# The attention normaliser as four 64x64 matmuls on four tiles of the array

### What is the reference?

```python
xn = layernorm(x)                                   # x: 16 x 2048 x 1024
q, k, v = heads(xn@Wq.T+bq), heads(xn@Wk.T+bk), heads(xn@Wv.T+bv)   # 16 heads of 64
q, k = fmap(q), fmap(k)                             # where(x > 0, x + 1, exp(x))
kv = einsum('bhnd,bhnm->bhdm', k, v)
k_sum = k.sum(axis=2)
normalizer = maximum(einsum('bhnd,bhd->bhn', q, k_sum), 1e-6)[..., None]
out = einsum('bhnd,bhdm->bhnm', q, kv) / normalizer
y = x + merge(out) @ Wo.T + bo + ffn(xn)            # ffn: 8 binary trees of 255 nodes
```

### What does the change do?

`s_kb` becomes dense: 64 columns for two heads, one in the upper and one in the lower 64 partitions. The zeroing of it by GpSimd goes, and one VectorE copy in place of two fills it. `norm` issues four matmuls of 64 rows by 64 columns instead of two of 128 by 128, each on its own tile of the array. The first two write their own halves of the first PSUM bank; the last two write the second bank with the halves exchanged. The logarithm, one instruction of 128x1024 before, becomes three: one of 128x512 and two of 64x512, which put the exchanged halves right. `norm` now waits for the features of both halves of the pair before its first matmul.

```diff
-        G.memset(s_kb[0], 0.0)
         G.memset(s_bd[0], 0.0).then_inc(g_zero, 1)
...
-        G.wait_ge(v_bd, 1)
         G.wait_ge(d_xt[0], 16 * TPB // 2)
-        G.memset(s_kb[1], 0.0)
         G.memset(s_bd[1], 0.0).then_inc(g_zero, 1)
...
-            S.activation(rn, pp[3], AF.Ln, bias=s_cns[:, 1:2]).then_inc(a_nl, 1)
+            S.activation(rn[:, 0:512], pp[3][:, 0:512], AF.Ln, bias=s_cns[:, 1:2])
+            S.activation(rn[0:64, 512:1024], pp[3][64:128, 512:1024], AF.Ln,
+                         bias=s_cns[64:128, 1:2])
+            S.activation(rn[64:128, 512:1024], pp[3][0:64, 512:1024], AF.Ln,
+                         bias=s_cns[0:64, 1:2]).then_inc(a_nl, 1)
             S.wait_ge(a_nl, k + 1)
             S.activation(rn, rn, AF.Exp, scale=-1.0).then_inc(a_rn, 1)
...
         def build_kb(b):
-            kb3 = s_kb[b].rearrange("p (j f) -> p j f", j=8)
             V.wait_ge(a_kvs, b + 1)
-            V.wait_ge(g_zero, b + 1)
-            V.tensor_copy(kb3[0:64, :, 0:64], kvs3[0:64, :, 64:65].broadcast_to([64, 8, 64]))
-            V.tensor_copy(kb3[64:128, :, 64:128],
-                          kvs3[64:128, :, 64:65].broadcast_to([64, 8, 64])).then_inc(v_kb, 1)
+            if b > 0:
+
+                V.wait_ge(v_bd, 1)
+            V.tensor_copy(s_kb[b][:, 0:512].rearrange("p (j f) -> p j f", j=8),
+                          kvs3[:, :, 64:65].broadcast_to([128, 8, 64])).then_inc(v_kb, 1)
 
         def build_bd(b):
             bd3 = s_bd[b].rearrange("p (j f) -> p j f", j=8)
+            V.wait_ge(g_zero, b + 1)
...
-            for h in range(2):
+            T.wait_ge(v_phi, 8 * g + 2 * pr + 2)
+
+            for h, r, c in ((0, 0, 0), (0, 64, 64), (1, 0, 64), (1, 64, 0)):
                 j = 2 * pr + h
-                T.wait_ge(v_phi, 8 * g + j + 1)
-                i = T.matmul(pp[3][:, 512 * h:512 * (h + 1)], s_kb[b][:, 128 * j:128 * (j + 1)],
-                             s_phi[:, 512 * j:512 * (j + 1)], start=True, stop=True)
+                i = T.matmul(pp[3][c:c + 64, 512 * h:512 * (h + 1)],
+                             s_kb[b][r:r + 64, 64 * j:64 * j + 64],
+                             s_phi[r:r + 64, 512 * j:512 * (j + 1)],
+                             start=True, stop=True, tile_position=(r, c))
             i.then_inc(t_n, 1)
```

### Where does the old version spend its time?

One profiled execution on the slowest core, in us unless ns is written; L12 is line 12 of the kernel. 1 busy time (PEld: TensorE's weight loads), 2 busy tenths in 40 slices (PEclk: granted clock), 3 DMA queues, 4 the chain that ended last, 5 costly groups with the idle time before them and its releaser, 6 DMA issues.

```text
span 973.5 us, 13552 instructions; the slowest of 8 cores (970.9 to 973.5 us)
## 1 busy us (share of the span) xinstructions
PE 946.2 (97%) x4912; PEld 433.6 (45%) x4912; DVE 485.0 (50%) x729; ACT 325.5 (33%) x450; POOL 17.2 (2%) x29
## 2 busy tenths in 40 slices
PE   2999999999999999999999999999999999999998
PEld 1444444444444444444444444444444444444443
DVE  4545556755468317714741671365157317614731
ACT  2254443444354107303510730274045107304510
POOL 3010000000010000000000000000000000000000
DMA  9859944434364130022012102700320130022011
GB/s 189 170 108 203 202 108 116 101 98 99 98 101 74 44 108 23 1 87 87 1 44 87 44 1 87 156 18 1 108 65 1 44 108 22 1 86 87 1 44 65
DMA packets 40337, 75.14 MB, mean 77 GB/s; under 512 B 19408, under 2 KB 19408, under 8 KB 40272
## 3 DMA queue, kind: packets, MB, share of 16 engines
q1 hardware_dynamic: 31312, 54.32, 18.4%
q0 software_dynamic: 8528, 18.88, 12.3%
q10 hardware_dynamic: 432, 1.08, 0.5%
HBM read 72.17 MB, written 16.78 MB: 91 GB/s over the span
## 4 chain that ended last, share of the span: by engine, by line
PE 95%; DMA 2%; DVE 1%; ACT 1%; issue 1%; ACTq 0%; DVEq 0%
PE p L835 23%; PE p L660 22%; PE p L800 22%; PE p L772 11%; PE p L824 11%; DMA s_wq<-x 2%; PE p L791 1%; PE p L813 1%; PE p L678 1%; PE p L650 1%; PE p L692 1%; ACT s_msk L406 0%; ACT s_msk L408 0%; DVE s_st L466 0%; ACT s_xnt L333 0%
## 5 line engine op out<-in xcount | busy, mean ns | idle before, releaser
L660 PE MATMUL p<-s_kvw,s_xnt 128*128 128x512 bf16 x1024 | 230.3, 382 | 5.5 <-ACT s_xnt L333 5.5
L800 PE MATMUL p<-s_xnt,s_win 128*128 128x512 bf16 x1024 | 231.4, 379 | 0.4 <-ACT s_wo L445 0.4
L835 PE MATMUL p<-s_kvw,s_msk 128*128 128x512 bf16 x1024 | 226.4, 379 | 0.0
L598 DVE TENSOR_TENSOR s_x<-p,s_x 128x1024 f32<-128x1024 f32 x31 | 38.0, 1224 | 244.4 <-PE p L835 244.4
L800 PEld LDWEIGHTS p<-s_xnt,s_win 128*128 128x128 bf16 x1024 | 100.1, 98 | 121.2 <-issue 0.8
L835 PEld LDWEIGHTS p<-s_kvw,s_msk 128*128 128x128 bf16 x1024 | 100.2, 98 | 120.8
L660 PEld LDWEIGHTS p<-s_kvw,s_xnt 128*128 128x128 bf16 x1024 | 99.4, 98 | 122.5 <-issue 9.4
L398 ACT ACTIVATE s_phi<-p,s_bcol 128x512 bf16<-128x512 f32 x64 | 43.8, 684 | 319.6 <-PE p L772 319.6
L824 PE MATMUL p<-s_wo,s_phi 128*128 128x512 bf16 x512 | 115.9, 379 | 0.0
L772 PE MATMUL p<-s_xnt,s_wq 128*128 128x512 bf16 x512 | 114.6, 379 | 0.0
L415 ACT ACTIVATE s_msk<-p,s_bcol 128x512 bf16<-128x512 f32 (+1 forms) x64 | 44.1, 689 | 103.5 <-DVE s_xn L573 102.0
(11 more groups left out here) (80 smaller groups left out, 478.9 us busy)
## 6 DMA issues: line engine op xcount, KB each, us to landing
s_x<-x SPq DMA_DIRECT2D x60, 512.0 KB, 4.0
y<-s_x SPq DMA_DIRECT2D x31, 512.0 KB, 2.8
s_wo<-wot POOLq DMA_DIRECT2D x2, 2048.0 KB, 21.0
s_win<-wint POOLq DMA_DIRECT2D x1, 4096.0 KB, 66.9
s_kvw<-woutt POOLq DMA_DIRECT2D x1, 4096.0 KB, 30.1
s_kvw<-wkt POOLq DMA_DIRECT2D x8, 256.0 KB, 18.9
s_kvw<-wvt POOLq DMA_DIRECT2D x8, 256.0 KB, 29.8
s_wq<-wqt POOLq DMA_DIRECT2D x1, 2048.0 KB, 37.3
```

Of the source, the lines that this page charges most:

```text
L660: i = T.matmul(pp[slot][:, 512 * half:512 * (half + 1)], s_xnt[g][:, 512 * c + 128 * q:512 * c + 128 * (q + 1)], s_w[:, 1024 * c + 512 * h ...
L800: i = T.matmul(pp[slot][:, 512 * ab:512 * (ab + 1)], s_win[:, 2048 * c + c0:2048 * c + c0 + 128], s_xnt[g][:, 512 * c:512 * (c + 1)], star ...
L835: i = T.matmul(pp[slot][:, 512 * half:512 * (half + 1)], s_msk[:, 512 * n + 128 * i_:512 * n + 128 * (i_ + 1)], s_wout[:, 1024 * n + 512 * ...
```

### How fast was the old version?

| what | value |
|---|---|
| median of 3 executions | 974.73 us (973.4 to 1004.05) |
| profiled execution | 974.59 us, span 973.5 us on the slowest core (970.9 to 973.5) |
| granted TensorE clock, all cores | 1.000 |
| PE (matmul) busy | 946.2 us, 97% |
| DVE (VectorE) busy | 485.0 us, 50% |
| ACT (ScalarE) busy | 325.5 us, 33% |
| chain that ended last | PE 95%, DMA 2%, DVE 1%, ACT 1%, issue 1% |
| the normaliser's matmuls (L791) | 64 of 128x128x512, 19.0 us busy |

### What did the forecast say?

PE, busy 97% of the span, was taken as the bound. Passes of 0.45 us against 0.43 add 0.5 us over 32 pairs, counted as nothing; ScalarE's growth and the dropped copies add none: 974.5 us, range 968.5 to 982.

### What happened to the run time?

The kernel needs nearly the same time, 0.43% more.

The kernel after takes 978.5 us (median; 978.08 to 978.92), the kernel before 974.26 us beside it: a ratio of 1.0043, 95% interval 1.0029 to 1.0056. It is slower by 4.2 us, a small loss, but clear of the noise.

The account below looks back on a forecast made before the run.

Parts of the forecast that it names:

- row halves of the array that don't overlap: Rival, normaliser's tiles on PE: each pass takes 0.22 us more, 7 us over 32, at 982 us; slower by over 2%: 0.04.
- I expect no PE wait: Q stretch: ScalarE idles 1.53 us ahead of the last logarithm, counts needing its bank stand two microseconds behind; no PE wait.
- about as slow as PE: Q stretch: with the longer logarithm ScalarE becomes about as slow as PE, with no PE wait expected.
- The size of the logarithm: ScalarE's logarithm: three instructions at a 0.6 us pitch, growing from 1.11 us to about 1.75 us.
- the pass: Normaliser's four tiles on PE: 0.08 + 3 x 0.016 + 0.22 + 0.10 = 0.45 us against 0.43; +0.5 us over 32 pairs.
- the saving of 0.22 us per pair: Normaliser on PE: one pass of 0.22 us for two matmuls of 0.43 us, 6.9 us saved, if shape changes cost nothing.
- put off the chain: Filling of `s_kb`: the dropped zeroing and copies lie off the chain that ended last, so no saving was counted.

### Why the prediction missed the loss

The forecast was no change, 974.5 us; the kernel became 4.2 us slower. The 978.5 us measured lie inside the stated range of 968.5 to 982 us, but that is luck: its upper part stood for row halves of the array that don't overlap, and they do.

**The main cause is ScalarE's logarithm, cut into three pieces, not the tiles.** With the split logarithm alone the old kernel took 978.66 us, 1.0038 of its time. With the tiles alone, the logarithm left whole, it took 974.69 us, 0.9997. Most of the loss falls in one of the eight groups of 512 tokens, the first of the second batch, which went from 91.7 to 94.4 us. With the logarithm whole in that group alone, the new kernel took 976.89 us, and that group 91.7 us. On the slowest cores the eight groups together grew by some 4.3 us: in the first of the second batch 0.87 us of longer wait for ScalarE and 1.7 us of lower clock behind it; 1.0 us in which the last normaliser of a group waits for the logarithm before it (0.14 us in seven groups); 0.5 us of the tile passes themselves; and 0.3 us in the first group.

**How 0.95 us of ScalarE became 2.7 us of PE.** In that group PE computes one matrix block between the logits of two trees, and the block's PSUM slot is the one that the first SiLU must empty. This wait stood in the profile before, as 1.21 us. The SiLU stands behind the last logarithm, its exponential, a table load and a VectorE product, in one chain. The split moved the exponential's start from 1.21 to 2.16 us behind the logarithm's, and PE's wait for the SiLU from 1.21 to 2.08 us. Behind the longer wait the granted clock fell from 2.4 to 1.2 GHz, and the sixteen matmuls after it took 5.30 us instead of 3.61. So 0.87 us are wait, 1.7 us are clock, and the rest of the 2.7 us is the late fourth normaliser (0.14 us) and the passes (0.06 us). It needs no small tile: with the logarithm split in that group alone, on full matmuls, the wait was 2.1 us on all cores and the clock fell on three of eight. What decides on which cores it falls, behind a wait of the same 2.1 us, stays open; in the new kernel all eight fell, in each of six executions, and with waits of 1.12 or 1.21 us at this place, or of 1.76 us in the first group, none did.

**The step that failed: "I expect no PE wait".** The prediction saw the logarithm grow and put the growth at nothing, since ScalarE idles for 1.53 us ahead of the last logarithm and the matmul of the tree counts, which needs that bank, stands two microseconds behind it. The idle time is slack for what comes earlier; it absorbs a logarithm of an earlier pair that ends late. The last logarithm itself starts only once its normaliser is there, so its own lengthening passes on to everything behind it, whatever idle time stands ahead of it. And of what stands behind it, only the tree counts' matmul was looked at. The profile before had the row that names the other one: the block's matmuls (L692), idle 1.2 us, released by ScalarE's SiLU (L418). A wait that already exists has no slack: of the 0.95 us, 0.87 us came through there (the logarithm now starts 0.58 us behind the start of the four tiles, where it started 0.74 us behind that of the two full matmuls).

The second wait that was put at nothing is that of the last normaliser of a group for its banks. ScalarE was to be "about as slow as PE" in the Q projections; it takes 4.27 us per pair there, against 3.90 us of PE, so it falls further behind with each pair. With the split logarithm and full matmuls the last normaliser isn't late, 0.33 us behind the logarithm's end; the tiles start 0.47 us behind it and so come 0.14 us late. Why the tiles need the longer distance wasn't tried.

**The size of the logarithm.** Three pieces at a pitch of 0.6 us were to make 1.75 us, 0.64 us more than the 1.11 us before. They start 0.69 and 0.70 us apart and last 0.68 us, 2.07 us in all, and the exponential starts 2.16 us behind the first start, 0.95 us more than before.

**What was right: the pass.** 0.45 us against 0.43 us was forecast from the 128x64 matmuls of the first stage, and 0.45 us was measured: 0.11 us into the shape, 0.34 us from the tiles' first start to that of the next full matmul. Four tiles do run at once, and the saving of 0.22 us per pair, which one pass instead of two matmuls could give, goes into the two changes of shape. That the sum agrees so well is partly luck: the four tiles start 3 to 4 ns apart, not 16, and going in cost 0.11 us, not 0.08. The weight loads show the change of shape as well: their unit is idle ahead of the tiles' loads for 13.9 us in 31 places of the trace, 0.45 us each, while in an unbroken row of full matmuls the loads run ahead. The Trainium skill, "TensorEngine Tiling (Array Packing)", section Key Properties, says that a change of tiling mode, not of tile alone, drains the engine; this trace agrees, with 0.45 us for a pass of four matmuls at once, where one full matmul costs 0.216 us.

**A smaller gain and a smaller loss.** Filling the sums with one VectorE copy instead of two (0.33 us of VectorE instead of 0.88) was put off the chain; it isn't, in the first group, where PE waits for the mask that VectorE computes behind it. With the tiles and a whole logarithm that group took 87.8 us instead of 88.4, with a wait of 0.81 us instead of 1.45. The split logarithm stands ahead of the same mask: in the new kernel the wait is 1.76 us, and the group takes 88.9 us.

### What carries over to other kernels?

A small matmul in another tile shape between full ones pays for entering and leaving the shape, so four tiles at once in place of two full matmuls gained nothing here (0.45 against 0.43 us). Whether the shape pays where many such matmuls follow each other was not tried. Before lengthening work on an engine with spare time, list the waits of the bound engine that this engine already ends: there no slack is left, and idle time ahead of the lengthened instruction doesn't help. Then compare the pitch of the two engines where they hand buffers to each other (4.27 against 3.90 us per pair here): the slower one sets when a bank comes free. A wait of the tensor engine can cost more than its length, since the clock behind it may fall: here 0.9 us of added wait brought 1.7 us of lower clock on top.

### What was not expected of the hardware?

ScalarE's instructions of 0.68 us follow each other 0.58 us apart when they start at the same partition, but 0.69 to 0.70 us apart, so without overlap, where the pieces change their input or output half. In the kernel before with the split logarithm, without the exchange, the step from 128 partitions to the lower 64 takes 0.58 us and that to the upper 64 takes 0.69 (ScalarE's timeline):

```profile
637.62 0.69 ACT L406 ACTIVATE s_msk<-p,s_cns 128x512 f32<-128x512 f32 x1
638.20 0.67 ACT L407 ACTIVATE s_msk<-p,s_cns 64x512 f32<-64x512 f32 x1
638.89 0.68 ACT L409 ACTIVATE s_msk<-p,s_cns 64x512 f32<-64x512 f32 x1
```

That it is the change of the first partition that costs the overlap is read from these rows and was not tried by itself. And behind a wait of 2.1 us, with one of 0.37 us a microsecond later, in an otherwise unbroken row of matmuls, the clock went to 1.2 GHz, on some cores or all, and cost another 1.7 us.
